# Two cross-attention layers in one kernel: new load layout and order, fp32 in place of split products in two places, key bias in two extra FC columns

**Profiler page.** The page is one execution under the profiler, slowest core; times in us unless marked ns, Lnnn a source line. Parts: engine busy times, 40 slices in busy tenths (PEclk is TensorE's granted clock), DMA queues, the critical chain, the costliest instruction groups (busy, mean ns, idle before and its releaser), DMA issues.

```text
span 78.7 us, 1485 instructions; the slowest of 8 cores (75.4 to 78.7 us)
## 1 busy us (share of the span) xinstructions
PE 61.7 (78%) x458; PEld 57.1 (73%) x458; DVE 59.6 (76%) x188; ACT 43.5 (55%) x137; POOL 38.3 (49%) x62
## 2 busy tenths in 40 slices
PE   5941667999119999939659897959999999999840
PEld 5921453999019999929559796949999998879730
DVE  0143685980878149999998999999999988987970
ACT  0610305389900999946709988510276799987300
POOL 6000589868000850799901483888989553200000
PEclk9999555699999999999999999999999999999999
DMA  0649999767998963000000000000000000000356
GB/s 3 202 77 253 285 294 338 180 116 181 261 292 269 282 222 132 33 4 0 0 0 0 8 0 0 4 0 0 0 0 8 0 0 4 0 0 0 133 191 209
DMA packets 6199, 7.83 MB, mean 100 GB/s; under 512 B 560, under 2 KB 4912, under 8 KB 6192
## 3 DMA queue, kind: packets, MB, share of 16 engines
q1 hardware_dynamic: 5232, 6.83, 29.9%
q10 hardware_dynamic: 960, 0.92, 4.2%
HBM read 6.70 MB, written 1.05 MB: 98 GB/s over the span
## 4 chain that ended last, share of the span: by engine, by line
DVE 32%; PE 20%; DMA 20%; ACT 9%; SPq 8%; issue 7%; DVEq 1%; ACTq 0%
DMA value_w<-in_values_w 20%; DVE scratch L899 10%; PE bank L584 5%; PE bank L586 4%; PE bank L585 4%; ACT prob L452 4%; DVE X L1111 3%; DVE lo L895 3%; DVE nmax L1039 2%; DVE Flo L895 2%; DVE nmax L1096 2%; DVE clo L895 2%; DVE outst L1059 2%; SPq L234 1%; PE bank L716 1%
## 5 line engine op out<-in xcount | busy, mean ns | idle before, releaser
L366 ACT ACTIVATE hi<-bank 128x512 fp32r<-128x512 f32 x12 | 7.1, 598 | 7.2 <-PE bank L683 6.2
L895 DVE TENSOR_TENSOR lo<-bank,hi 128x512 fp32r<-128x512 f32 x12 | 8.0, 682 | 0.4 <-ACT hi L366 0.4
L584 PE MATMUL bank<-Whi,chi 128*128 128x256 f32 x24 | 7.4, 307 | 0.3 <-DVE clo L895 0.3
L288 POOL TENSOR_TENSOR wide_var<-mv,epsilon 128x6 f32<-128x6 f32 x4 | 0.8, 202 | 12.8 <-DVE mv L1021 12.8
L298 POOL TENSOR_TENSOR prob<-prob,ri 128x512 f32<-128x512 f32 x4 | 4.5, 1130 | 5.1 <-DVE ri L1044 5.1
L452 ACT ACTIVATE prob<-bank,nmax 128x128 f32<-128x128 f32 x16 | 5.7, 381 | 2.3 <-DVE nmax L1039 2.3
L585 PE MATMUL bank<-Wlo,chi 128*128 128x256 f32 x24 | 6.7, 279 | 0.0
L586 PE MATMUL bank<-Whi,clo 128*128 128x256 f32 x24 | 6.7, 279 | 0.0
L330 POOL TENSOR_TENSOR residual<-X,key_bias_row 128x512 f32<-128x512 f32 x4 | 5.1, 1278 | 3.1 <-DVE X L1074 3.1
L324 POOL TENSOR_TENSOR residual<-O,biases 128x512 f32<-128x512 f32 x4 | 5.3, 1331 | 1.8 <-DVE O L1053 1.8
L445 ACT ACTIVATE tT<-bank,cc 128x256 f32<-128x256 f32 x8 | 3.4, 472 | 4.0 <-PE bank L586 4.0
(11 more groups left out here) (137 smaller groups left out, 226.2 us busy)
## 6 DMA issues: line engine op xcount, KB each, us to landing
YV<-in_yv SPq DMA_DIRECT2D x3, 256.0 KB, 9.4
value_w<-in_values_w SPq DMA_DIRECT2D x2, 384.0 KB, 13.3
out<-X SPq DMA_DIRECT2D x3, 256.0 KB, 2.6
row<-in_rows SPq DMA_DIRECT2D x1, 640.0 KB, 12.7
WqT<-in_wqT SPq DMA_DIRECT2D x2, 257.0 KB, 8.9
X<-in_x SPq DMA_DIRECT2D x2, 256.0 KB, 10.3
X<-in_x ACTq DMA_DIRECT2D x2, 256.0 KB, 8.7
turned<-in_turned_w SPq DMA_DIRECT2D x1, 512.0 KB, 16.6
```

The costliest lines, as they stand in the source:

```text
L366: act.activation(dst, src, ACT.Copy, scale=scale).then_inc(s, 1)
L584: pe.matmul(dst, hi, rhi, start=first, stop=False)
L895: dve.tensor_tensor(dst, src, high.bitcast(F32), ALU.subtract).then_inc(s, 1)
```

**Old kernel.**

| | before |
|---|---|
| two runs | 80.90, 82.69 us |
| profiled execution: its time / its span | 80.93 / 78.7 us |
| spans of the eight cores | 75.4 to 78.7 us |
| TensorE matmul busy | 61.7 us (78%) |
| VectorE busy | 59.6 us (76%) |
| ScalarE busy | 43.5 us (55%) |
| GpSimd busy | 38.3 us (49%) |
| chain by engine | VectorE 32%, TensorE 20%, DMA 20%, ScalarE 9%, SyncE's issues 8% |
| DMA | 6199 packets, 7.83 MB; 4912 packets between 512 B and 2 KB |

**Computes.**

```python
def _cma(x1, x2, ln1_g, ln1_b, ln2_g, ln2_b, Wq, bq, Wk, bk, Wv, bv, Wo, bo):
    x1n, x2n = _ln(x1, ln1_g, ln1_b), _ln(x2, ln2_g, ln2_b)
    q, k, v = x1n @ Wq + bq, x2n @ Wk + bk, x2n @ Wv + bv
    attn = softmax(einsum('bqe,bke->bqk', q, k) * e ** -0.5)
    return einsum('bqk,bke->bqe', attn, v) @ Wo + bo
# layer 0: x (64,128,256), ctx_512 and fside (64,128,128), width E = 256
output = _cma(x, ctx_512, a_...) + _cma(x, fside, v_...) + x
x = _ln(output, ln_g, ln_b) @ fc_W + fc_b + output
# layer 1: plain cross attention of x on ctx_512, bq, bk, bv, bo all present
x = x + softmax(((x @ Wq + bq) @ (ctx @ Wk + bk).T) * 256 ** -0.5) @ (ctx @ Wv + bv) @ Wo + bo
```

**Change tried.** Loads: X, YV and Y1T are laid out on the host so that each partition's data of a group lies in one run; their order is new, and the broadcast `b1_rows` (256 KB) becomes four columns of `cols`, which GpSimd repeats and TensorE transposes. Layer-0 queries (`A`) and the last projection (`W1`) are fp32 products with no low parts. The key bias of layer 1 becomes two more columns of `F` (`FCN = 258`). The output bias of layer 0 is added to `W` of the first attention, whose probabilities sum to one. Input statistics of X and YV are separate steps with the epsilon added on VectorE. All engine orders and bank tables are new. The core of the diff:

```diff
-            sp.dma_start(X[0][:], sequences(x, 0)).then_inc(x_loaded[0], 16)
-            sp.dma_start(YV[1][:].rearrange("p b a d -> p b (a d)"), sequences(yv, 1)).then_inc(yv_loaded[1], 16)
...
+            sp: X[0], Wk[1], X[1], YV[0], YV[1], X[2], YV[2], X[3], YV[3], value_w[0], key_w1, value_w[1],
+                fcW, row, turned, Y1T, value_w1          (act: Wk[0], WqT[0], WqT[1])
-            sp before: X[0], YV[1], WqT[0], YV[2], Wk[1], WqT[1], key_w1, value_w[0], b1_row, X[3], value_w[1],
-                YV[3], turned, Y1T, fcW, row, value_w1   (act: YV[0], Wk[0], X[1], X[2])
...
+            def queries(g, a):
+                pe.wait_ge(A_ready[a], 1)
+                pe.wait_ge(xT_copied[g], 1)
+                last = product(bank[T_BANK[g]][:, 256 * a:256 * a + 256],
+                               *((A[a][:, d, :], xT[g][:, 256 * d:256 * d + 256]) for d in range(CQ)))
...
-                split(bank[PROJ1_BANK[g][b]][:, 0:256], chi[g][:, at], clo[g][:, at],
-                      Whi[:, 2, :], Wlo[:, 2, :], True, True).then_inc(proj1_ready, 1)
+                pe.matmul(bank[PROJ1_BANK[g][b]][:, 0:256], c1T[g][:, 128 * b:128 * b + 128], W1f[:],
+                          start=True, stop=True).then_inc(proj1_ready, 1)
...
+            def key_bias_F():
+                dve.wait_ge(M_copied, 1)
+                dve.tensor_copy(Ff[:, :, DQ + 1:DQ + 2], Mf[:, :, DK:DK + 1]).then_inc(Fwr_made, 1)
+                dve.wait_ge(wr_turned, 1)
+                dve.wait_ge(Ff_made, 1)
+                for d in range(CQ):
+                    last = dot(8 + d, Ff[:, d, 0:DQ], bank[WR_BANK][:, 0:256], 0.0, Ff[:, d, DQ:DQ + 1])
+                last.then_inc(Fwr_made, 1)
+            def key_bias(g, b):
+                dve.wait_ge(c1_ready, 1)
+                dve.wait_ge(fc_ready, PER * g + b + 1)
+                dve.tensor_scalar(X1[g][:, b, DQ:DQ + 1], bank[FC_BANK[g][b]][:, DQ + 1:DQ + 2], cc[:, 3:4], None,
+                                  ALU.add).then_inc(r1_parted, 1)
...
+            def bias_W():
+                dve.wait_ge(bo_summed, 1)
+                dve.wait_ge(W_multiplied[0], 1)
+                dve.tensor_tensor(Wf[:], bank[W_BANK[0]][:, 0:256], bo_row[:], ALU.add).then_inc(W_biased, 1)
...
-            def low_x(g):          # also out: low_A, low_W1, low_ctx1, fold_bq1, offset_r1,
-            def bias_x(g):         # key_bias_products (GpSimd), key_bias_sums (ScalarE)
...
             vector, from the first probabilities on:
+            invert_sums(0)
+            average_F()
+            sum_biases()
+            largest(2)
+            invert_sums(1)
+            largest(3)
+            bias_W()
...
             tensor, first queries:
+            queries(0, 0)
+            warm_clock(3, bank[T_BANK[0]][:, 256:384])
+            turn_x(1)
+            queries(0, 1)
+            queries(1, 0)
+            queries(1, 1)
+            turn_yv(0)
+            turn_x(2)
+            values(0)
+            queries(2, 0)
+            scores(0)
```

More of the change, by code:

```diff
@@ L34, with build @@
 CQ, CE = DQ // 128, E // 128
-WARM, FILL = 8, 2
 STATS = PER + 2 * PER
+FCN = DQ + 2
 G1, BQ1, BK, BV = 0, 4, 6, 12
-G2, B2, LNG, BO1, FCB, NCOL = 16, 18, 20, 22, 24, 26
+G2, B2, LNG, BO1, FCB, B1, NCOL = 16, 18, 20, 22, 24, 26, 30
 BO, LNG_ROW, LNB_ROW, BV1_ROW, NROW = 0, 2, 3, 4, 5
-WARM_BANK = 7
-M_BANK, W1_BANK, C1_BANK, WR_BANK = 7, 3, 1, 0
-F_BANK, BIAS_BANK = 6, 5
+B1_BANK, M_BANK, W1_BANK, C1_BANK, WR_BANK, MEAN_BANK, BIAS_BANK = 1, 4, 7, 2, 7, 0, 1
 K_BANK = (0, 3)
[L49 to L69, removed]
+A_BANK = (2, 5)
+AT_BANK = (4, 7)
+V_BANK = (6, 4)
+W_BANK = (3, 5)
+XT_BANK = (6, 2, 5, 5)
+YVT_BANK = (4, 2, 1, 0)
+T_BANK = (0, 3, 7, 2)
+PT_BANK = (5, 7, 3, 5)
+CT_BANK = (6, 0, 3, 1)
+PROJ_BANK = (2, 6, 5, 7)
+OT_BANK = (0, 2, 1, 0)
+FC_BANK = ((6, 3), (5, 7), (4, 1), (6, 3))
+X1T_BANK = (0, 2, 0, 6)
+T1_BANK = (5, 7, 3, 2)
+S1_BANK = ((2, 4), (5, 1), (5, 0), (1, 3))
+P1T_BANK = (0, 6, 7, 2)
+C1T_BANK = (4, 2, 1, 6)
+PROJ1_BANK = ((6, 4), (5, 0), (7, 4), (3, 5))
+def build(nc, x, yv, y1T, cols, rows, wk, wqT, values_w, layer1_keys_w, layer1_values_w, fc_w, turned_w, out):
     with ExitStack() as stack:
@@ L101, in build @@
         warm = sb("warm", [128, 2])
-        epsilon, nhalf = sb("epsilon", [128, STATS]), sb("nhalf", [128, STATS])
-        base = sb("base", [128, STATS])
+        nhalf, base = sb("nhalf", [128, 2 * PER]), sb("base", [128, 2 * PER])
+        b1_rep = sb("b1_rep", [128, 2 * CQ, 128])
         C = [sb(f"C{a}", [128, DK]) for a in range(2)]
@@ L160, in build @@
         consts_made, idents_made = sem("consts_made"), sem("idents_made")
[L161 to L166, removed]
+        C_made, bo_summed = [sem(f"C_made{a}") for a in range(2)], sem("bo_summed")
@@ new lines, in build @@
+        b1_repeated, b1_turned = sem("b1_repeated"), sem("b1_turned")
+        K_ready = [sem(f"K_ready{a}") for a in range(2)]
+        K_copied = [sem(f"K_copied{a}") for a in range(2)]
+        A_multiplied = [sem(f"A_multiplied{a}") for a in range(2)]
+        A_copied = [sem(f"A_copied{a}") for a in range(2)]
+        A_turned = [sem(f"A_turned{a}") for a in range(2)]
+        A_ready = [sem(f"A_ready{a}") for a in range(2)]
+        c_ready = sem("c_ready")
+        V_ready = [sem(f"V_ready{a}") for a in range(2)]
@@ L281, in sum_rows @@
-            def sum_rows():
-                pool.wait_ge(rows_loaded, 16)
[L283 to L294, removed]
+                pool.wait_ge(consts_made, 5)
@@ L296, in norm_probs, with norm_x @@
+            def norm_x(g):
+                before_scalars(x_rooted, g + 1)
+                for b in range(PER):
+                    last = pool.tensor_scalar(xn[g][:, b, :], X[g][:, b, :], mv[g][:, b, 0:1], rstd[g][:, b:b + 1],
+                                              ALU.subtract, ALU.mult)
+                last.then_inc(x_normed[g], 1)
             def norm_probs(g):
@@ L377, in copy_keys @@
                                           bias=col[:, BK + 2 * a + e:BK + 2 * a + e + 1], scale=1.0)
-                last.then_inc(K_copied, 1)
+                last.then_inc(K_copied[a], 1)
             def copy_values(a):
-                act.wait_ge(V_ready, a + 1)
+                act.wait_ge(V_ready[a], 1)
                 for e in range(CE):
@@ L466, in high_o @@
                 copy(hi[g][:], bank[OT_BANK[g]][:], ohi_made)
-            def key_bias_sums(g):
-                act.wait_ge(r1_multiplied, g + 1)
-                for b in range(PER):
-                    last = act.activation(residual[g][:, b, :], residual[g][:, b, :], ACT.Copy, accum_out=r1_sum[g][:, b:b + 1])
-                last.then_inc(r1_summed, 1)
             def high_x1(g):
@@ L505, in _ @@
             copy_A(0)
+            copy_keys(1)
+            copy_A(1)
+            copy_xT(0)
+            copy_xT(1)
             norm_ctx(0)
-            copy_keys(1)
-            high_x(0)
-            copy_A(1)
+            copy_yvT(0)
+            copy_xT(2)
+            copy_t(0)
             norm_ctx(1)
-            copy_values(0)
-            copy_yvT(0)
-            high_x(1)
-            copy_yvT(1)
+            copy_t(1)
+            copy_yvT(1)
+            exps(0)
+            norm_ctx(2)
@@ L515, in _ @@
+            copy_xT(3)
+            copy_t(2)
+            norm_ctx(3)
+            copy_yvT(2)
+            exps(1)
+            copy_yvT(3)
+            copy_t(3)
+            copy_values(0)
+            copy_probT(0)
+            exps(2)
+            copy_values(1)
+            exps(3)
+            high_W(1)
+            high_ctx(0)
+            copy_probT(1)
             high_W(0)
             copy_M()
-            norm_ctx(2)
-            copy_t(0)
-            copy_values(1)
-            copy_t(1)
@@ L592, in product, with warm_clock, turn_columns, turn_b1 @@
                 return last
-            def warm_clock(products):
+            def warm_clock(products, unused):
                 pe.wait_ge(consts_made, 1)
                 for _ in range(products):
-                    pe.matmul(bank[WARM_BANK][:, 0:128], zeros[:], zeros[:], start=True, stop=True)
+                    pe.matmul(unused, zeros[:], zeros[:], start=True, stop=True)
+            def turn_columns(dst, src, n, ready):
+                for k in range(n):
+                    last = pe.transpose(dst[:, 128 * k:128 * k + 128], src[:, k, :], ident[:])
+                last.then_inc(ready, 1)
+            def turn_b1():
+                pe.wait_ge(idents_made, 2)
+                pe.wait_ge(b1_repeated, 1)
+                turn_columns(bank[B1_BANK], b1_rep, 2 * CQ, b1_turned)
             def keys(a):
-                pe.wait_ge(C_made, a + 1)
+                pe.wait_ge(C_made[a], 1)
                 pe.wait_ge(Wk_loaded[a], 16)
@@ L629, in values @@
                                    (Wv[a][:, 128 * e:128 * e + 128], C[a][:]))
-                last.then_inc(V_ready, 1)
+                last.then_inc(V_ready[a], 1)
```

(211 more changed lines are left out.)

567 lines of the change are left out of this document (265 added, 302 removed).

**Estimate beforehand.** The prediction took loads to bound the kernel first, then VectorE from the column averages at 32.07 us. 80.9 us less 7 (earlier start) less 1 (VectorE) plus 2.5 (TensorE, new waits) gave 75.4 us, range 71.5 to 79.5.

**Effect.** New time over old: 0.952, so faster.

| | before | after |
|---|---|---|
| median of all runs | 82.52 us (10 runs, 80.90 to 83.56) | 77.65 us (11 runs, 76.71 to 78.30) |
| ratio, with its 95% interval | 1 | 0.952 (0.9434 to 0.9606) |
| profiled execution: its time / its span | 80.93 / 78.7 us | 77.23 / 75.5 us |
| granted clock, mean of each core | 0.934 to 1.000 | 0.983 to 1.000 |

A forecast was written before the change was run, and what follows sets the result against it.

The forecast's parts named there:

- Faster, and by about how much: Whole kernel: 75.4 us, between 71.5 and 79.5; faster by over 2% at 0.86, within 2% 0.09, slower 0.05.
- The sum: Whole kernel: 80.9 us less 7 in front, less 1 for VectorE, plus 2.5 for TensorE and new waits, gives 75.4.
- The kernel is bound by its loads at first: Front: the chain sits 15.46 us on a value-weight load landing at 23.14 us, ahead of the layer-0 queries on TensorE.
- Queries and scores can be under way near 15 us: Front: with X, YV and query weights loaded first, queries and scores start near 15 us; scores came at 27.70 us.
- VectorE starts its long stretch about 7 us earlier than at 32.07 us: Column averages: they need `rows` and `turned`, whose loads close at an estimated 24 to 25 us, so start 7 us earlier.
- What that stretch holds changes little: VectorE from the averages on: some 6 us of operations go out, about 5 us come in; 1 us less.
- TensorE pays: TensorE: fp32 products take about 0.45 us where three-product splits take about 0.36 us, some 2 us more in all.
- GpSimd loses wide operations, which may ease VectorE: GpSimd: eight wide operations go, which may ease VectorE; no size given.
- Merged layout: Loads: X, YV and the query weights are merged into longer runs; no separate size given.

**Why the prediction was right, and where a step of it missed.**

**Faster, and by about how much: right.** Forecast was 75.4 us from 80.9, a ratio of 0.932; measured 77.65 us, ratio 0.952, inside the range of 71.5 to 79.5. The main cause is the order of the loads, together with engine programs that can use it. With the loads issued in the old order and all else new, the kernel took 81.45 us (0.9979 of before): the whole gain is lost. With the new loads and the old programs it took 83.4 us and in its best run 81.39 us, against 81.94 us before; how much that is stays open, but a gain near 4 us it is not.

**The sum, 7 us off in front of the column averages and 1.5 us added behind them: two misses that offset each other.** The 1.5 us were 1 us less for VectorE and 2.5 us more for TensorE and new waits. By the medians of the eight cores the averages began 2.0 us earlier (30.8 to 28.8 us), and the stretch from there to the last additions did not grow but shrank by 1.5 us (42.4 to 40.9 us). Together that is 3.5 us where the sum had 5.5. The front was put far too high and the rest too low, and that the time came out as near as it did is in part luck.

**"The kernel is bound by its loads at first", the chain sitting on a value-weight load: right as a reading, but that load is not what decides.** TensorE no longer meets the value weights before the first queries, because its program has them later. What the new order of issue buys is the first key and query weights. `Wk[0]` lands at 3.2 us on the profiled core, and at 7.66 us when it goes out behind a 256 KB tile; with the old order the chain hangs on `WqT[0]` on five cores, on `Wk[1]` on two and on `Wk[0]` on one. The first `A` then comes at 13.45 to 15.00 us in place of 9.50 to 10.54, on the profiled core I estimate about half of that as slower products after TensorE had stood idle (5.7 us for what took 3.5). `A` holds up VectorE's next statistics and those GpSimd's first normalisation, which on the profiled cores is 4.0 us later (16.64 for 12.61 us), and with it the end, 3.8 us later by the medians.

**"Queries and scores can be under way near 15 us": half right.** The first queries began at 12.71 us, the first scores at 22.41 us. What held them up was neither a load nor VectorE's sums but GpSimd: the normalised X, and the scale and shift of YV.

**"VectorE starts its long stretch about 7 us earlier than at 32.07 us", the step that failed.** It took the landing of `turned` as what the averages would wait for. The landing was forecast well, 24 to 25 us for a measured 23.8. But the averages began at 28.65 us, 3.4 us earlier on the profiled cores in place of 7, and 2.0 us by the medians of all cores, since 32.07 us was the latest of the eight. GpSimd was busy for 17.7 of the 19 us from 12 to 31 us. The forecast priced none of that row, though the diff changed it: the normalisation of X went from times-and-plus to minus-and-times, and one instruction of 128x256 from 0.554 to 1.222 us. With the old form put back, and two small steps more, the kernel took 74.86 us (0.9217) and the averages began at 26.29 us, 2.4 us earlier. There `turned` landed at 25.6 us, so the load the forecast went by is again close behind; the rest of the missing gain stays open.

**"What that stretch holds changes little", less 1 us: right in sign and near in size.** From the averages to the start of the last additions it was 41.07 to 42.59 us on the cores of before and is 40.91 to 40.97 us after. In the kernels that keep after's programs behind the averages, the same stretch is 40.94 us on the profiled core both with the old order of loads (32.67 to 73.61) and with the cheaper normalisation (26.29 to 67.23), so a microsecond in the front is a microsecond at the end. This also says why the old order gives the time of before: the new programs save 1.5 us behind the averages, and with the old loads they reach them 1.9 us later than before (32.7 for 30.8 us by the medians), with the slower normalisation in them. VectorE's busy time fell by 7.8 us, from 59.6 to 51.8, and its share of the chain from 32% to 4%, yet the stretch shrank by 1.5 us only, because TensorE became the limit, full in this view of stretches of after (us, then busy us of TensorE, its weight loads, VectorE, ScalarE and GpSimd, each with its instructions):

```profile
40.00:50.00 10.00, 10.00 (x89) 10.00 (x88) 9.33 (x26) 4.20 (x9) 4.66 (x5) 1.00 0.00 0
50.00:60.00 10.00, 10.00 (x86) 9.78 (x85) 9.43 (x35) 3.73 (x7) 3.57 (x4) 1.00 0.01 3
```

VectorE, at 9.3 and 9.4, is close behind. With 16 products of 0.12 us taken from the FC layer the stretch fell by 0.7 us and not by 1.9.

**"TensorE pays", about 2 us: wrong in sign for the queries.** The fp32 query is longer on TensorE but needs no low part. With the split queries and their low parts put back the kernel took 79.51 us (0.9707), 1.9 us more, as TensorE waited 5.0 us for low parts made by VectorE and ran its products after the longest wait at the lower clock. The prediction had booked the fp32 products as a loss of some 2 us; those of the queries are a gain of about that, with the low parts where this run had them. The last projection alone was not tried.

**"GpSimd loses wide operations, which may ease VectorE": borne out at the averages.** They are six dots of `turned` with `row`, two operands in SBUF. Four of them took 1260 ns in the mean before, under GpSimd's wide tensor-tensor operations, and 700 ns after. In after three of the four take 0.47 to 0.60 us, and the one that starts at 30.26 us, while GpSimd runs `norm_probs(0)` (30.06 to 31.22), takes 1.25 us. By the Trainium skill (SBUF — State Buffer, section "Who interferes with whom") a VectorE instruction with two inputs in SBUF contends with a GpSimd instruction that reads SBUF; this trace agrees beside GpSimd's tensor-tensor, but beside its tensor-scalar of F (27.84 to 30.09) the dots took 0.39 to 0.60 us, and there the measurement decides. What this is worth in the time was not measured.

**Merged layout: no part of it.** With the old layout and the new order the kernel took 77.69 us (0.9508), although X and YV landed 2 us later.

**What to carry to other kernels.**

When a change takes a load wait away, price the engine that will be next in line on the same data, here GpSimd's row of roots and normalisations, and look at each of its instructions whose operation changes, even where the values stay the same. An order of loads and the engines' programs are one thing: neither showed a gain here without the other, though the new programs carried the slower normalisation in that comparison, and the old order with the cheaper one was not run. Compare all cores before taking a start time from one: here the profiled core of before was 1.3 us later than the median of its eight. A late first weight costs twice where it leaves TensorE idle, by the wait and by the slower products behind it. A longer product on a busy engine can pay for itself where it takes away a step on another engine whose place in a fixed order, not whose load, decides when it comes.

**What the runs showed of the hardware that was not expected.**

- GpSimd's two-operation tensor-scalar on 128x256 fp32 took 0.554 us as multiply and add, 1.222 us as subtract and multiply, with other scalars read. With a single multiply (the scaling of F) two took 2.25 us, so about 1.12 us each: the short form without the addition is hardly faster than the slow pair.
- VectorE's dots of two SBUF operands took 0.39 to 0.60 us, and 1.25 us beside a GpSimd tensor-tensor (0.83 to 1.51 us on the profiled core before).
- The clock row does not show every slow stretch. With the old order of loads in the kernel after, four transposes and six filler products took 1.06 and 1.49 us on cores 1 and 7, for 0.60 and 0.83 us in after; the row reads 5 there on core 1 and 9 on core 7.
- The clock fell to 0.5, the lower of its two levels (1.2 GHz), right after TensorE had stood idle for 3.1 us at the start of the split queries (12.76 to 15.87 us), and was back two slices later. In the kernel after, with its longest early wait at 1.5 us and filler products between, it stayed at 2.4 GHz until the last slices.
